# Feed-forward tiles: the down product one tile behind gate and up in place of two

## The chip, the cores and the metric

One core of a Trainium2 chip runs the whole program. TensorE (PE) multiplies, with its weight loads shown apart as PEld; VectorE (DVE), ScalarE (ACT) and GpSimd (POOL) work on elements; SyncE (SP) issues most of the DMAs. The metric is the device time of one execution in microseconds (us), the median of some runs. Lower is better.

## The reference, cut to what matters

2048 tokens (8 sequences of 256) of width 512 go through two layers. Each layer is a half-weighted feed-forward block, an attention block, and a second half-weighted feed-forward block. The change touches the four feed-forward blocks alone:

```python
# layer 0 (ternary weights, scales ag, au, ad); layer 1 has low-rank additions to its weights
gate = einsum('bsh,ih->bsi', x, Wg) * ag
up   = einsum('bsh,ih->bsi', x, Wu) * au
h    = silu(gate) * up
out  = einsum('bsi,hi->bsh', h, Wd) * ad

x = x + 0.5 * L0_ffn(layernorm(x))
x = x + L0_attn(layernorm(x))
x = x + 0.5 * L0_ffn(layernorm(x))
x = x + 0.5 * L1_ffn(layernorm(x))
x = x + L1_attn(layernorm(x))
x = x + 0.5 * L1_ffn(layernorm(x))
```

The hidden width is 1376. All of it is float32.

## The kernel before

**Stages.** The program runs in phases: the first feed-forward block (one chain with the weights of layer 0), a merge that adds the low-rank products to the weights of layer 1, the first attention, a second chain of two feed-forward blocks (layer 0, then layer 1), the second attention, and a third chain with the weights of layer 1. The tokens x stay in on-chip memory throughout.

**Tiling.** A block handles the 2048 tokens in `NG` = 4 groups of 512 (`GROUP`), each of four token tiles. The hidden width is cut into `NM` = 11 tiles m of 128 (the last has 96). Matrices are held as a high and a low part, and each product is the sum of three matmuls (`PASSES`: high by high, high by low, low by high).

**TensorE's order** is written out by hand in `ffn_tensor`. `gate_up(g, n, m)` (line 204) makes gate and up of hidden tile m for the 512 tokens of a group: 2 x 4 x 3 = 24 matmuls of 128x512 into PSUM banks 0 and 1 for even m, 2 and 3 for odd m. `down(g, n, m)` (line 215) multiplies hidden tile m with its rows of the down matrix for four token tiles: 4 x 3 = 12 matmuls, which accumulate over m in banks 4 to 7. `transposes(g, half)` (line 191) turns two normalised token tiles of the next group by 8 matmuls: half 0 into banks 2 and 3, half 1 into banks 0 and 1. `group` puts these in order; `LAG` says how many tiles `down` stays behind `gate_up`, and `HR = LAG + 1` is the number of hidden tiles kept in the ring `hT`. A chain's last group has no successor, so it runs no transposes.

**What each step waits for.** Semaphores join the engines. ScalarE makes silu of gate (L262); VectorE multiplies with up (L317, semaphore `h`); ScalarE copies that as the high part into slot m mod `HR` of the ring (L264, `h_hi`); VectorE subtracts for the low part (L320, `h_lo`). `down` waits for `h_lo` of its tile, and down tile 0 also for the residual of the group before (`acc_free`). `gate_up` of tile m waits until hidden tile m - 2 has left its PSUM banks.

**The next group's tokens.** VectorE takes the token statistics after hidden tile 4, aggregates after tile 5, and normalises half 0 (two operations, L298) after tile 8. Half 1 is normalised after tile 10, into the same two buffers `xn`, so it waits until the transposes of half 0 are done (`t_done`). ScalarE copies each half of the transposed tokens as the high part (L251), VectorE subtracts for the low part (L306), and the next group's first gate tile waits for both halves (`x_lo`). Then VectorE adds the residual from banks 4 to 7 to x (L327, L329 in layer 0; L331 in layer 1), each token tile as its last down product is done.

**Weights.** SyncE loads weight tiles through two staging buffers, and GpSimd splits them into high and low parts (L164, L166), in the first group of a chain, and again at the change of layer within the second chain. There a tile's split waits until its old weights have been used by the last group of the old layer (`down_done` for tile m, `acc_done` for the last tile). GpSimd also computes the reciprocal deviations for normalising (`rstd`).

Of the kernel before, what the change touches and what calls it, by code (L numbers as in the profile page):

```python
# [20 lines left out]
NM = -(-INTER // P)  # L21
GT = 4
GROUP = GT * P
NG = TOK // GROUP
LAG = 2
HR = LAG + 1


# [4 lines left out]
def width(m):  # L33

    return min(P, INTER - m * P)
# [147 lines left out]
def ffn_tensor(pe, s, M, C, ps, first, layers):  # L183


    def transposes(g, half):
        bank = 2 - 2 * half
        pe.wait_ge(s.xn, GT * g + 2 * half + 2)
        for t in range(2):
            for k in range(KD):  # L190
                last = pe.transpose(ps[:, bank + t, k * P:(k + 1) * P], M.xn[:, t, k * P:(k + 1) * P], C.ident[:, :])  # L191
        last.then_inc(s.t_done, 1)

    def gate_up(g, n, m):
        if m == 0:
            pe.wait_ge(s.x_lo, 2 * g + 2)
        if m >= 2:
            pe.wait_ge(s.h, NM * g + m - 1)
        pe.wait_ge(s.w_split, (n * NM + m) * 3 + 2)
        for i, (w, done) in enumerate(((M.gate, s.gate_done), (M.up, s.up_done))):  # L200
            for k in range(KD):
                c = m * D + k * width(m)
                for q, (a, b) in enumerate(PASSES):
                    last = pe.matmul(ps[0:width(m), 2 * (m % 2) + i, :], w[a][:, c:c + width(m)], M.xT[b][:, k, :],  # L204
                                     start=(k == 0 and q == 0), stop=(k == KD - 1 and q == 2))
            last.then_inc(done, 1)

    def down(g, n, m):
        if m == 0:
            pe.wait_ge(s.acc_free, GT * g + GT)  # L210
        pe.wait_ge(s.w_split, (n * NM + m) * 3 + 3)
        pe.wait_ge(s.h_lo, NM * g + m + 1)
        for t in range(GT):
            for q, (a, b) in enumerate(PASSES):
                last = pe.matmul(ps[:, 4 + t, :], M.hT[a][0:width(m), m % HR, t * P:(t + 1) * P],  # L215
                                 M.down[b][0:width(m), m, :], start=(m == 0 and q == 0),
                                 stop=(m == NM - 1 and q == 2))
            if m == NM - 1:
                last.then_inc(s.acc_done, 1)
            elif t == GT - 1:  # L220
                last.then_inc(s.down_done, 1)

    def group(g, n, more):
        for m in range(NM):
            gate_up(g, n, m)
            if m >= LAG:
                down(g, n, m - LAG)
        if more:
            pe.wait_ge(s.h, NM * g + NM - 1)
            transposes(g + 1, 0)  # L230
        down(g, n, NM - 2)
        if more:
            pe.wait_ge(s.h, NM * g + NM)
            transposes(g + 1, 1)
        down(g, n, NM - 1)

    transposes(first * NG, 0)
    transposes(first * NG, 1)
    for n in range(first, first + len(layers)):
        with pe.Fori(0, NG - 1) as i:  # L240
            group(n * NG + i, n, True)
        group(n * NG + NG - 1, n, n + 1 < first + len(layers))
# [1424 lines left out]
```

## Time and profile before

| | |
|---|---|
| median of 3 runs (lowest to highest) | 2431.59 us (2431.41 to 2432.36) |
| the profiled execution | 2431.89 us |
| its span, first to last instruction | 2430.1 us |
| mean granted TensorE clock | 0.965 |
| busy: TensorE, VectorE, ScalarE, GpSimd | 94%, 42%, 30%, 30% |

Busy shares are of the span. The granted clock is given as a share of 2.4 GHz; its two levels are 1.00 and 0.50. Matmuls overlap in the pipeline: a matmul of 128x512 is listed with 0.39 us, while the next one begins some 0.23 us after it, so starts are compared with starts. "x8" in a timeline row means eight instructions merged into one row. A bracket gives the time that the engine stood idle just before, and whom it waited for.

### The profile page before, as it was taken

The numbers are of one execution on the slowest core, as the hardware profiler recorded it, in microseconds if no ns is written. First come the engines' busy times: TensorE is split into PE (matmuls) and PEld (weight loads), VectorE is DVE, ScalarE is ACT, GpSimd is POOL, SyncE is SP. The second block draws the span as 40 slices with busy tenths as digits, with TensorE's granted clock in tenths as the row PEclk, the third lists the DMA queues.
The fourth block names the chain that finished last, engine by engine and source line by source line (L and its number), as shares of the span: only waits on it lengthen the run. The fifth ranks groups of instructions, "written<-read, shape, count | busy, mean of one in ns | idle before, by whom it ended". The sixth has DMA issues, their size and how long they took to land.

```text
span 2430.1 us, 36038 instructions
## 1 busy us (share of the span) xinstructions
PE 2283.9 (94%) x13942; PEld 1891.2 (78%) x13942; DVE 1025.7 (42%) x2547; ACT 726.9 (30%) x1564; POOL 730.5 (30%) x634
## 2 busy tenths in 40 slices
PE   6999997889999699999999999969999997999999
PEld 5888886778888578888888888857778785888887
DVE  2323324245665533233242222168777774232221
ACT  1112110044554312121111111137666663111111
POOL 6500002334344382000730000026666665700000
PEclk9999997599999889999999999979999998999999
DMA  5200004600000031000310000020000001300000
GB/s 160 58 0 0 0 1 142 226 1 1 1 0 1 14 106 34 0 0 0 91 40 1 0 0 0 1 74 2 2 3 2 2 2 39 102 18 15 2 18 18
DMA packets 40362, 71.43 MB, mean 29 GB/s; under 512 B 5776, under 2 KB 7568, under 8 KB 40240
## 3 DMA queue, kind: packets, MB, share of 16 engines
q1 hardware_dynamic: 29216, 49.70, 6.9%
q10 hardware_dynamic: 11024, 20.06, 2.3%
q8 instruction: 82, 1.34, 0.2%
q14 instruction: 40, 0.33, 0.0%
HBM read 57.09 MB, written 12.65 MB: 29 GB/s over the span
## 4 chain that ended last, share of the span: by engine, by line
PE 84%; DVE 6%; issue 4%; ACT 2%; POOL 2%; DMA 1%; SPq 0%; DVEq 0%; POOLq 0%; ACTq 0%
PE ps L204 40%; PE ps L215 19%; PE ps L536 6%; PE ps L1061 3%; PE ps L1099 3%; PE ps L1084 2%; PE ps L1115 2%; PE ps L1453 2%; PE ps L1070 2%; PE ps L191 1%; PE ps L1132 1%; POOL sb_a_p L511 1%; DVE sb_a_p L1290 1%; PE ps L1450 1%; DVE sb_a_sums L831 1%
## 5 line engine op out<-in xcount | busy, mean ns | idle before, releaser
L204 PE MATMUL ps<-sb_ffn_xT_hi,sb_ffn_gate_hi 128*128 128x512 f32 (+1 forms) x704 | 277.2, 394 | 7.1 <-DVE sb_ffn_xT_lo L306 7.1
L204 PE MATMUL ps<-sb_ffn_xT_lo,sb_ffn_gate_hi 128*128 128x512 f32 (+1 forms) x704 | 276.4, 393 | 0.0
L204 PE MATMUL ps<-sb_ffn_xT_hi,sb_ffn_gate_lo 128*128 128x512 f32 (+1 forms) x704 | 276.4, 393 | 0.0
L215 PE MATMUL ps<-sb_ffn_down_hi,sb_ffn_hT_hi 128*128 128x512 f32 (+1 forms) x704 | 276.2, 392 | 0.0
L204 PE MATMUL ps<-sb_ffn_xT_lo,sb_ffn_up_hi 128*128 128x512 f32 (+1 forms) x704 | 274.3, 390 | 0.0
L204 PE MATMUL ps<-sb_ffn_xT_hi,sb_ffn_up_hi 128*128 128x512 f32 (+1 forms) x704 | 274.2, 390 | 0.0
L204 PE MATMUL ps<-sb_ffn_xT_hi,sb_ffn_up_lo 128*128 128x512 f32 (+1 forms) x704 | 274.2, 389 | 0.0
L215 PE MATMUL ps<-sb_ffn_down_hi,sb_ffn_hT_lo 128*128 128x512 f32 (+1 forms) x704 | 274.1, 389 | 0.0
L215 PE MATMUL ps<-sb_ffn_down_lo,sb_ffn_hT_hi 128*128 128x512 f32 (+1 forms) x704 | 274.1, 389 | 0.0
L264 ACT ACTIVATE sb_ffn_hT_hi<-sb_ffn_act 128x512 fp32r<-128x512 f32 (+1 forms) x176 | 111.2, 632 | 516.7 <-DVE sb_ffn_act L317 516.7
L317 DVE SCALAR_TENSOR_TENSOR sb_ffn_act<-ps,sb_ffn_act 128x512 f32<-128x512 f32 (+1 forms) x88 | 60.8, 691 | 446.7 <-PE ps L204 446.7
L317 DVE SCALAR_TENSOR_TENSOR sb_ffn_act<-ps,sb_ffn_au,sb_ffn_act 128x512 f32<-128x512 f32 (+1 forms) x88 | 66.0, 751 | 414.9 <-PE ps L204 414.9
L146 POOL TENSOR_SCALAR sb_ffn_var_eps<-sb_ffn_mv 128x4 f32<-128x4 f32 x16 | 3.2, 197 | 731.3 <-DVE sb_ffn_mv L289 731.0
L1022 POOL TENSOR_TENSOR sb_a_p<-sb_a_p,sb_a_recip 128x512 f32<-128x512 f32 (+1 forms) x128 | 185.1, 1467 | 0.4 <-DVE sb_a_recip L1305 0.3
L320 DVE TENSOR_TENSOR sb_ffn_hT_lo<-sb_ffn_act,sb_ffn_hT_hi 128x512 fp32r<-128x512 f32 (+1 forms) x176 | 131.3, 746 | 122.8 <-ACT sb_ffn_hT_hi L264 122.8
L204 PEld LDWEIGHTS ps<-sb_ffn_xT_hi,sb_ffn_gate_hi 128*128 128x128 f32 (+1 forms) x704 | 131.8, 187 | 38.3 <-DVE sb_ffn_xT_lo L306 8.3
L204 PEld LDWEIGHTS ps<-sb_ffn_xT_hi,sb_ffn_gate_lo 128*128 128x128 f32 (+1 forms) x704 | 131.8, 187 | 30.1
L204 PEld LDWEIGHTS ps<-sb_ffn_xT_lo,sb_ffn_gate_hi 128*128 128x128 f32 (+1 forms) x704 | 132.0, 187 | 29.5
L204 PEld LDWEIGHTS ps<-sb_ffn_xT_lo,sb_ffn_up_hi 128*128 128x128 f32 (+1 forms) x704 | 130.6, 186 | 29.6
L215 PEld LDWEIGHTS ps<-sb_ffn_down_hi,sb_ffn_hT_lo 128*128 128x128 f32 (+1 forms) x704 | 132.1, 188 | 27.5
L204 PEld LDWEIGHTS ps<-sb_ffn_xT_hi,sb_ffn_up_hi 128*128 128x128 f32 (+1 forms) x704 | 130.6, 186 | 29.5
L215 PEld LDWEIGHTS ps<-sb_ffn_down_hi,sb_ffn_hT_hi 128*128 128x128 f32 (+1 forms) x704 | 132.2, 188 | 27.3
(174 smaller groups left out, 4598.9 us busy)
## 6 DMA issues: line engine op xcount, KB each, us to landing
sb_ffn_stage<-in_L_gate SPq DMA_DIRECT2D x20, 256.0 KB, 2.7
sb_ffn_stage<-in_L_up SPq DMA_DIRECT2D x20, 256.0 KB, 2.7
sb_ffn_stage<-in_L_down SPq DMA_DIRECT2D x20, 256.0 KB, 2.6
sb_ffn_stage<-merged_gate SPq DMA_DIRECT2D x20, 256.0 KB, 2.7
sb_ffn_stage<-merged_up SPq DMA_DIRECT2D x20, 256.0 KB, 2.6
sb_ffn_stage<-merged_down SPq DMA_DIRECT2D x20, 256.0 KB, 2.6
sb_a_p<-in_a_w SPq DMA_DIRECT2D x18, 256.0 KB, 5.7
out<-sb_x SPq DMA_DIRECT2D x4, 1024.0 KB, 4.3
```

Source lines behind the costliest of these rows:

```text
L204: last = pe.matmul(ps[0:width(m), 2 * (m % 2) + i, :], w[a][:, c:c + width(m)], M.xT[b][:, k, :], start=(k == 0 and q == 0), stop=(k == KD ...
L215: last = pe.matmul(ps[:, 4 + t, :], M.hT[a][0:width(m), m % HR, t * P:(t + 1) * P], M.down[b][0:width(m), m, :], start=(m == 0 and q == 0) ...
L264: act.activation(M.hT[0][0:r, m % HR, :], M.act[0:r, m % 2, :], ACT.Copy).then_inc(s.h_hi, 1)
L317: dve.scalar_tensor_tensor(out=a, in0=ps[0:r, 2 * (m % 2) + 1, :], scalar=scale, in1=a, op0=ALU.mult, op1=ALU.mult).then_inc(s.h, 1)
L320: dve.tensor_tensor(M.hT[1][0:r, m % HR, :], a, f32(M.hT[0][0:r, m % HR, :]), ALU.subtract).then_inc(s.h_lo, 1)
L536: last = pe.matmul(out, left(a), right(b), start=(j == 0 and q == 0), stop=(j == n - 1 and q == 2))
L1022: pool.tensor_tensor(rows_of(n, u), rows_of(n, u), per_head(M.recip, u, n), ALU.mult).then_inc(s.p, 1)
L1061: last = pe.matmul(ps[:, 7, n * SEQ:(n + 1) * SEQ], M.w[w][a][:, k, t * P:(t + 1) * P], M.xT[b][:, k, :], start=(k == 0 and q == 0), stop= ...
L1070: last = pe.matmul(ps[:, 7, t * SEQ:(t + 1) * SEQ], M.xT[a][:, k, t * P:(t + 1) * P], M.w["wv"][b][:, k, h * SEQ:(h + 1) * SEQ], start=(k ...
L1084: last = pe.matmul(ps[:, j, qt * P:(2 * qt + 1) * P], M.q[rows, t % 2, e, qt * P:(qt + 1) * P], M.k[rows, t % 2, 0:(qt + 1) * P], start=Tr ...
L1099: last = pe.transpose(ps[:, 4 + (3 * u + n) % 2, j * P:(j + 1) * P], M.p[:, u % PBUFS, j, n * P:(n + 1) * P], C.ident[:, :])
L1115: last = pe.matmul(ps[2 * HD1 * j:2 * HD1 * (j + 1), 6, kt * P:SEQ], M.vx[:, kt, UH * t + j, 2 * HD1 * e:2 * HD1 * (e + 1)], pT[:, u % 2, ...
```

## The change

The down product follows one tile behind gate and up. `LAG` goes from 2 to 1, and with it the ring of hidden tiles from three slots to two. The loop in `group` then issues the down tiles 0 to 9 itself, so the one between the two halves of the token transposes is removed from there, and one down tile (10) is left behind the transposes:

```diff
-LAG = 2
+LAG = 1
 HR = LAG + 1
...
     def group(g, n, more):
         for m in range(NM):
             gate_up(g, n, m)
             if m >= LAG:
                 down(g, n, m - LAG)
         if more:
             pe.wait_ge(s.h, NM * g + NM - 1)
             transposes(g + 1, 0)
-        down(g, n, NM - 2)
         if more:
             pe.wait_ge(s.h, NM * g + NM)
             transposes(g + 1, 1)
         down(g, n, NM - 1)
```

Everything else is as it was: the instructions, their shapes and their counts, and the order on every engine but TensorE.

## Rows read from the trace of the kernel before

**Rows 1.** The page, engine totals and the granted clock in 40 slices
```profile
PE 2283.9 (94%) x13942; PEld 1891.2 (78%) x13942; DVE 1025.7 (42%) x2547; ACT 726.9 (30%) x1564; POOL 730.5 (30%) x634
...
PEclk9999997599999889999999999979999998999999
```

**Rows 2.** Waits of TensorE: line, releaser, us in total, times, longest
```profile
PE ps L191 <- DVE sb_ffn_xn L298: 41.5, 6, 16.5
...
PE ps L204 <- DVE sb_ffn_xT_lo L306: 7.1, 3, 2.4
```

**Rows 3.** One group: stretch, its us; PE, PEld, DVE, ACT, POOL busy; clock; DMA
```profile
118.70:210.40 91.70, 91.70 (x413) 75.36 (x412) 28.09 (x45) 17.88 (x25) 1.21 (x2) 1.00 0.00 0
```

**Rows 4.** Chain that ended last, in order of time: start, length, work
```profile
186.71 5.44 PE ps L204 x24
194.87 5.56 PE ps L204 x24
```

**Rows 5.** Timeline of all engines at a group's end: start, length, instruction
```profile
201.99 0.69 DVE L320 TENSOR_TENSOR sb_ffn_hT_lo<-sb_ffn_act,sb_ffn_hT_hi 96x512 fp32r<-96x512 f32 x1 [0.70 <-ACT sb_ffn_hT_hi L264]
...
202.78 1.02 PEld L191 LDWEIGHTS ps<-sb_ident,sb_ffn_xn 128*128 128x128 f32 x8
203.01 1.03 PE L191 MATMUL ps<-sb_ident,sb_ffn_xn 128*128 128x128 f32 x8
...
203.80 0.48 PE L215 MATMUL ps<-sb_ffn_down_hi,sb_ffn_hT_hi 128*128 128x512 f32 x1
...
204.08 1.00 DVE L298 TENSOR_SCALAR sb_ffn_xn<-sb_x,sb_ffn_mv,sb_ffn_rstd 128x512 f32 x2 [1.41 <-PE ps L191]
...
206.62 1.03 PE L191 MATMUL ps<-sb_ident,sb_ffn_xn 128*128 128x128 f32 x8
...
207.41 0.47 PE L215 MATMUL ps<-sb_ffn_down_hi,sb_ffn_hT_hi 96*128 96x512 f32 x1
...
207.69 1.02 ACT L251 ACTIVATE sb_ffn_xT_hi<-ps 128x1024 fp32r<-128x1024 f32 x1 [2.58 <-PE ps L191]
...
208.75 1.23 DVE L306 TENSOR_TENSOR sb_ffn_xT_lo<-ps,sb_ffn_xT_hi 128x1024 fp32r<-128x1024 f32 x1 [2.38 <-ACT sb_ffn_xT_hi L251]
...
210.22 0.39 PE L204 MATMUL ps<-sb_ffn_xT_hi,sb_ffn_gate_hi 128*128 128x512 f32 x1
```

**Rows 6.** Timeline of VectorE: the last operation of the residual
```profile
215.07 0.69 DVE L329 TENSOR_TENSOR sb_x<-ps,sb_x 128x512 f32 x1
```

**Rows 7.** Timeline of all engines at the second chain's start
```profile
853.74 1.36 DVE L298 TENSOR_SCALAR sb_ffn_xn<-sb_x,sb_ffn_mv,sb_ffn_rstd 128x512 f32<-128x512 f32 x2 [2.06 <-PE ps L191]
...
855.16 1.57 PEld L191 LDWEIGHTS ps<-sb_ident,sb_ffn_xn 128*128 128x128 f32 x8 [1.85 <-DVE sb_ffn_xn L298]
```

**Rows 8.** Busy time of VectorE's normalising (L298) alone, at two group ends
```profile
203.70:207.10 3.40, 1.00 (x2) 1.00 0.00 0
...
1221.40:1224.80 3.40, 2.29 (x2) 1.00 0.18 49
```

**Rows 9.** Timeline of TensorE, two waits in the second attention
```profile
1632.62 0.94 PE L1084 MATMUL ps<-sb_a_k,sb_a_q 32*128 32x128 f32 x16 [1.74 <-DVE sb_a_mx L1290]
...
1657.20 0.66 PE L1099 MATMUL ps<-sb_ident,sb_a_p 128*128 128x128 f32 x4
1658.94 1.09 PE L1099 MATMUL ps<-sb_ident,sb_a_p 128*128 128x128 f32 x8 [1.08 <-POOL sb_a_p L1022]
```

**Rows 10.** Busy time and granted clock, behind the waits and at a chain's start
```profile
1634.20:1637.60 3.40, 3.40 (x18) 3.40 (x17) 3.20 (x15) 1.50 (x6) 3.40 (x4) 0.51 0.00 0
1660.40:1664.00 3.60, 3.60 (x50) 2.90 (x50) 3.57 (x20) 3.49 (x12) 3.60 (x4) 1.00 0.02 5
851.70:859.40 7.70, 3.94 (x16) 3.14 (x16) 3.67 (x4) 3.24 (x3) 6.05 (x7) 0.50 0.41 105
```

**Rows 11.** Timelines of GpSimd and TensorE in the first group
```profile
35.27 1.29 POOL L166 TENSOR_TENSOR sb_ffn_up_lo<-sb_ffn_stage,sb_ffn_up_hi 128x512 fp32r<-128x512 f32 x1
...
37.72 0.39 PE L204 MATMUL ps<-sb_ffn_xT_hi,sb_ffn_gate_hi 128*128 128x512 f32 x1
```

## The prediction, made before the changed kernel ran

> **What bounds the kernel now.** I read the page first: TensorE is busy 94% of the span, and its granted clock is near full in almost every slice [rows 1]. So within the feed-forward stages the question is only whether TensorE ever stands still. The list of TensorE's waits says that it does so at the start of a chain (the transposes wait for the normalised tokens, 41.5 us in 6 waits over all; the first gate tile waits for the token parts, 7.1 us in 3), and no row there names the hidden tiles [rows 2]. A window over one whole group shows 91.70 us busy of 91.70 at a granted clock of 1.00 [rows 3]. A feed-forward group is therefore pure TensorE time: whatever is put between two of its instructions as an empty stretch is added to the end of the kernel in full, and whatever is only reordered costs nothing.
>
> The unit prices come from the chain of work. A gate-and-up tile is 24 matmuls in 5.44 us, and the next one begins 8.16 us after it (186.71 to 194.87), so a down tile is 8.16 - 5.44 = 2.72 us [rows 4].
>
> **The loop of eleven tiles: no cost.** Gate and up tile m is followed by down tile m - 1 in place of m - 2. The wait that moves is the one on the low half of hidden tile m - 1. For the last tile, up ends near 203.01 - 2.72 = 200.3, as one down tile lies between it and the transposes at 203.01; the low half is done at 201.99 + 0.69 = 202.68 [rows 5], so some 2.4 us after up. In the new loop 2.72 us of down tile m - 2 and 5.44 us of gate and up tile m lie between, 8.16 us in all, and 5.7 us of slack are left. The ring of two is safe in time by program order: the copy into slot m mod 2 waits for up tile m, which TensorE issues behind down tile m - 2. Down tile 0 now comes after two gate-and-up tiles (10.88 us) and not three (16.32 us). It needs the residual of the group before: that ends at 215.07 + 0.69 = 215.76 [rows 6], 5.5 us after the group's first matmul at 210.22 [rows 5], which leaves over 5 us. Gate tile 2 waits for hidden tile 0, which down tile 0 ahead of it has already needed. Token statistics and the first half's normalising on VectorE sit behind the same hidden tiles as before. Where they delay a hidden tile they eat of the 5.7 us, so I cost them at nothing; without that cover each microsecond would be one per group.
>
> **The end of a group with a successor: the cost.** Before, the order is gate/up 10, down 8, first transposes, down 9, second transposes, down 10. After, it is gate/up 10, down 9, first transposes, second transposes, down 10: the work is the same, but nothing lies between the transposes any more. The second half's tokens are normalised into the two buffers that the first transposes read, so VectorE starts only when these are done. The trace gives the whole chain [rows 5]: first transposes from 203.01, VectorE released at 204.08, its two operations take 1.00 us, to 205.08. Before, down tile 9 runs from 203.80 beside this and the second transposes start at 206.62, long after the tokens are there: the stall is hidden by down tile 9. At a chain's start the same wait is open, and there the load for the transposes is issued at 855.16, 0.06 us behind the end of VectorE's work at 853.74 + 1.36 = 855.10 [rows 7]. So the load comes at 205.14. Its first weights are not hidden behind a running matmul: eight loads take 1.02 us [rows 5], about 0.13 for the one ahead of the first matmul, which gives 205.28. From first to second transposes that is 2.27 us, against 3.61 before. The down tile that leaves this place is paid in the loop with 2.72. Net: 2.27 + 2.72 - 3.61 = **1.38 us for each group**.
>
> Bounds for that term: with the load wholly hidden it is 1.25. If the 0.10 us that a down tile costs more between transposes (206.62 - 203.80 = 2.82 against 2.72) doesn't come back it is 1.48. I take 1.38, as an idle array has nothing to hide a load behind.
>
> What is late next? The second transposes, ScalarE's copy and VectorE's subtraction lead to the next gate tile: 206.62, 207.69, 208.75, and 208.75 + 1.23 = 209.98, ahead of 210.22 [rows 5]. This chain hangs on the second transposes alone, takes as long as transposes and down tile 10 together (3.60 us), and moves with them. VectorE finishes the first half's subtraction 1.2 us after 205.1 and is free before ScalarE's second copy ends, so it adds nothing. SyncE and its DMAs, and the queue of GpSimd, keep their order.
>
> How often: four groups in the first chain, eight in the second, four in the third, 16 groups, of which three have no successor in their chain. So 13 places. In 12 the normalising takes 1.00 or 1.01 us as in the first row of [rows 8]. In the one at the change of layer (1221.40 to 1224.80) it takes 2.29, because GpSimd is splitting the next layer's weights at that moment. This splitting is released by a down tile of the old layer, the last one ahead of the first transposes, both before (tile 8) and after (tile 9), so the overlap remains. There the term is 1.38 + 1.29 = 2.67.
>
> **The clock.** The idle stretch at the 12 places lies between the modelled end of the first transposes (203.01 + 1.03 = 204.04) and 205.14: 1.10 us. The nearest row is a wait of 1.08 us with transposes on both sides [rows 9], and the stretch behind it is granted 1.00 [rows 10]. So I take no loss there. At the change of layer the idle stretch is about 1.10 + 1.29 = 2.4 us, longer than the 1.74 us wait [rows 9] behind which 3.4 us ran at a granted 0.51 [rows 10], that is at 1.2 GHz, which cost half of it, 1.7 us. I add these 1.7 once; the other bound is nothing.
>
> A rule of the Trainium skill speaks against this change (TensorE: Matmul & The Clock Gate, "Part 4: PE-mode transpose"): transposes do not count as busy for the clock in the way that matmuls do. By it the two blocks of transposes would stand beside the 1.10 us as further idle time. In the trace, 16 transposes at a chain's start leave the clock at 0.50 [rows 10], which agrees; the 1.08 us wait between transposes that kept 1.00 speaks against. What it would make of the time is the first rival.
>
> **Chain ends: nothing.** In three groups there is no transpose: gate/up 10, down 9, down 10, where before down 8 also came between. Down 10 needs its hidden tile 2.72 us after up, and has it at 202.68 against a load due at 202.78 [rows 5], some 0.1 us ahead: 0 to 0.1 us each, taken as 0. The residual and the output hang on down 10 as before.
>
> **Sum.** 12 x 1.38 = 16.6; 2.7 at the change of layer; 1.7 of clock: 20.9 us. The profiled execution is 2431.89 us (span 2430.1, 1.8 around it), 0.3 over the median of 2431.59 and within the spread of the three runs, so the sum holds for the median too: 2431.6 + 20.9 = **2452.5 us**, slower by 0.86%.
>
> **Rivals.**
> - The clock falls at every place. If transposes don't hold the clock up, about 3 us with no matmul in them lie in front of each down 10, and each of the 13 places costs 1.7 us: 12 x 1.7 = 20.4 more, 2473 us; 2463 if half of them. For it: the 1.74 us wait that did lower the clock, and the 0.50 at a chain's start. Against: the 1.08 us row [rows 9, 10].
> - Not slower: the weights pace TensorE in the first group of each layer. If GpSimd's splits were what the gate tiles wait for, one down tile fewer would remain behind the last gate tile (2.72 us at three chain starts), and at the change of layer nine down tiles would release their weights 5.44 us earlier: 13.6 us back. Against the low end of the stalls and no clock loss (12 x 1.25 + 2.5 = 17.5), 2435.5 us is left, within the bound of "same". It decides where a split ends after TensorE is ready. The trace has the split of up tile 2 done at 35.27 + 1.29 = 36.56, and its gate tile starts at 37.72 [rows 11], 1.2 us later; in the new order that tile comes another 2.72 us later. TensorE's waits name no split in these stages [rows 2]. So very unlikely.
> - The stall is hidden after all, as if VectorE had the second half ready early: 2431.6. Its operands' buffers are read by the first transposes, and VectorE idles 1.41 us ahead of its start [rows 5], waiting for just that. Hardly possible.
>
> **How the numbers follow.** Forecast (stalls exposed, clock lost at no more than a few places) 0.76, by itself 2448 to 2455; clock at about half of the places or more 0.16; weights as the pace 0.03; stall hidden 0.03; slower for another reason 0.02. The range: the low end is the stalls at their low bound with no clock loss, 2431.6 + 17.5 = 2449, less 2 us for an error of the reading, 2447; the high end takes in seven places with the clock lost, 2464. Beyond these lie the all-places case and the two unlikely rivals. A difference of 0.2%, 4.9 us, is about what a measurement of this kernel can tell from no change: slower 0.93, same 0.05, faster 0.02.
>
> **What would show it.** Right: 13 new idle rows of the second transposes, released by the normalised tokens, about 1.1 us each by the profile's ends and one near 2.4; the group's window 93.1 us in place of 91.7; no idle ahead of any down tile; a granted clock of 1.00 behind all but the longest. Wrong: waits of down tiles on the hidden tile's low half inside the loop, half-clock stretches behind the transposes, or a next gate tile that starts more than 3.6 us behind the second transposes.

## The result and the profile after

The changed kernel takes 2447.76 us (median of 4 runs, 2444.35 to 2449.50) against 2431.76 us for the kernel before: a ratio of 1.0064, 95% interval 1.0046 to 1.0081. It is 16.0 us slower by the medians; 20.9 were forecast. Two repeats on other chips gave 1.0068 (1.0055 to 1.0081) and 1.0060 (1.0046 to 1.0074). A ratio rests on all the runs, so it can differ a little from the quotient of the two medians. The profiled execution took 2444.35 us, with a span of 2442.6.

The page of the changed kernel, the lines that answer to [rows 1]:

```profile
PE 2281.1 (93%) x13942; PEld 1886.2 (77%) x13942; DVE 1022.3 (42%) x2547; ACT 727.0 (30%) x1564; POOL 730.2 (30%) x634
...
PEclk9999997699999899999999999989999998999999
```

TensorE is still busy nearly all the time, with the same count of instructions. Line numbers up to L230 are unchanged, those behind are one lower (L297 is L298 of before). The waits of TensorE, against [rows 2]:

```profile
PE ps L191 <- DVE sb_ffn_xn L297: 57.4, 19, 16.6
...
PE ps L204 <- DVE sb_ffn_xT_lo L305: 7.1, 3, 2.4
```

The transposes' wait on normalised tokens has gone from 6 times and 41.5 us to 19 times and 57.4 us: 13 new waits, 15.9 us. The first gate tile's wait is unchanged, and no row of the list names a hidden tile or a down tile. Where the 13 waits stand, by the timeline of a group's end (against [rows 5]):

```profile
206.05 1.03 PE L191 MATMUL ps<-sb_ident,sb_ffn_xn 128*128 128x128 f32 x8
...
207.12 1.00 DVE L297 TENSOR_SCALAR sb_ffn_xn<-sb_x,sb_ffn_mv,sb_ffn_rstd 128x512 f32 x2 [1.41 <-PE ps L191]
...
208.18 0.86 PEld L191 LDWEIGHTS ps<-sb_ident,sb_ffn_xn 128*128 128x128 f32 x8 [1.34 <-DVE sb_ffn_xn L297]
208.18 1.09 PE L191 MATMUL ps<-sb_ident,sb_ffn_xn 128*128 128x128 f32 x8 [1.10 <-DVE sb_ffn_xn L297]
...
209.03 0.48 PE L215 MATMUL ps<-sb_ffn_down_hi,sb_ffn_hT_hi 96*128 96x512 f32 x1
...
209.31 1.02 ACT L250 ACTIVATE sb_ffn_xT_hi<-ps 128x1024 fp32r<-128x1024 f32 x1 [1.16 <-PE ps L191]
...
210.36 1.22 DVE L305 TENSOR_TENSOR sb_ffn_xT_lo<-ps,sb_ffn_xT_hi 128x1024 fp32r<-128x1024 f32 x1 [0.96 <-ACT sb_ffn_xT_hi L250]
...
211.86 0.40 PE L204 MATMUL ps<-sb_ffn_xT_hi,sb_ffn_gate_hi 128*128 128x512 f32 x1
```

The first transposes start at 206.05 and the second at 208.18, with 1.10 us idle ahead of them. VectorE's two operations take 1.00 us from 207.12, and nothing else is left between. Behind them the chain to the next gate tile goes as before. Windows of one group (against [rows 3]), of both sides of that stall, and of the change of layer:

```profile
212.00:305.00 93.00, 91.91 (x414) 75.34 (x413) 28.09 (x45) 16.59 (x24) 1.21 (x2) 1.00 0.00 0
205.50:209.00 3.50, 2.40 (x20) 1.99 (x18) 2.04 (x4) 1.02 (x1) 0.00 (x0) 1.00 0.00 0
209.00:212.50 3.50, 3.50 (x18) 2.91 (x17) 2.38 (x4) 2.31 (x2) 0.00 (x0) 1.00 0.00 0
1229.00:1232.60 3.60, 1.15 (x12) 0.94 (x10) 3.29 (x3) 1.02 (x1) 3.43 (x4) 1.00 0.25 70
1232.60:1236.00 3.40, 3.40 (x10) 2.67 (x9) 2.13 (x4) 1.02 (x1) 1.99 (x3) 0.50 0.25 71
1236.00:1239.40 3.40, 3.40 (x16) 2.78 (x15) 3.33 (x6) 0.00 (x0) 2.01 (x3) 1.00 0.19 58
```

A group takes 93.0 us with 91.9 busy; before it was 91.70 of 91.70. The clock is at 1.00 on both sides of the common stall. At the change of layer it is lost behind the stall, for 3.4 us at 0.50, and is then back. The timeline there:

```profile
1229.26 1.27 POOL L166 TENSOR_TENSOR sb_ffn_gate_lo<-sb_ffn_stage,sb_ffn_gate_hi 128x512 fp32r<-128x512 f32 x1
...
1229.31 2.26 DVE L297 TENSOR_SCALAR sb_ffn_xn<-sb_x,sb_ffn_mv,sb_ffn_rstd 128x512 f32<-128x512 f32 x2 [1.41 <-PE ps L191]
1230.50 0.79 POOL L164 TENSOR_SCALAR sb_ffn_up_hi<-sb_ffn_stage 128x512 fp32r<-128x512 f32 x1
...
1231.71 1.12 PE L191 MATMUL ps<-sb_ident,sb_ffn_xn 128*128 128x128 f32 x8 [2.45 <-DVE sb_ffn_xn L297]
```

GpSimd splits a weight tile (1229.26, 1230.50) while VectorE normalises, and that takes 2.26 us; the second transposes stand idle for 2.45 us.

To compare whole traces I add up the steps from one group's first gate matmul to the next one's. "Inner" are the ten such steps that begin behind a chain's first group, "first" the three that begin with it; "attention" are the two steps from a chain's last group across the attention to the next chain's first. Three traces of each kernel, in us, with the mean granted clock of each execution:

| trace | inner (10) | of it at the change of layer | first (3) | attention (2) | span | clock |
|---|---|---|---|---|---|---|
| before | 917.1 | 91.8 | 281.5 | 1111.5 | 2430.1 | 0.965 |
| before, again | 917.2 | 91.7 | 281.9 | 1106.8 | 2425.8 | 0.967 |
| before, third | 917.5 | 91.8 | 281.2 | 1110.4 | 2429.2 | 0.965 |
| changed | 933.2 | 95.9 | 284.3 | 1105.0 | 2442.6 | 0.968 |
| changed, again | 933.2 | 95.9 | 285.3 | 1103.3 | 2442.0 | 0.968 |
| changed, third | 931.5 | 94.3 | 286.1 | 1104.9 | 2442.8 | 0.966 |

Where the time came from: an inner group without the change of layer went from 91.71 to 93.03 us, 1.32 us more. Over the means of three traces the inner steps cost 15.4 us and the first ones 3.7, together 19.1, and the attention phases, in which no instruction was changed, gave 5.2 back. That leaves 13.9, and the spans differ by 14.1.

### The profile page after: what moved, and what is told of

The parts are those of the page before. It is cut to its first block, busy times and chain, and to the rows that moved or that the text cites. A ratio compares the mean times of both kernels' runs of the same rounds, so it can differ in the third digit from the quotient of the medians.

```text
span 2442.6 us, 35930 instructions
## 1 busy us (share of the span) xinstructions
PE 2281.1 (93%) x13942; PEld 1886.2 (77%) x13942; DVE 1022.3 (42%) x2547; ACT 727.0 (30%) x1564; POOL 730.2 (30%) x634
## 4 chain that ended last, share of the span: by engine, by line
PE 84%; DVE 7%; issue 4%; POOL 2%; ACT 2%; DMA 1%; SPq 0%; DVEq 0%; POOLq 0%; ACTq 0%
PE ps L204 40%; PE ps L215 19%; PE ps L535 6%; PE ps L1060 3%; PE ps L1098 3%; PE ps L1083 2%; PE ps L1114 2%; PE ps L1452 2%; PE ps L191 2%; PE ps L1069 2%; PE ps L1131 1%; POOL sb_a_p L510 1%; DVE sb_ffn_xn L297 1%; DVE sb_a_p L1289 1%; PE ps L1449 1%
## 5 line engine op out<-in xcount | busy, mean ns | idle before, releaser
L261 ACT ACTIVATE sb_ffn_act<-ps,sb_ffn_ag 128x512 f32<-128x512 f32 (+1 forms) x88 | 60.7, 690 | 325.7 <-PE ps L204 325.7
L215 PEld LDWEIGHTS ps<-sb_ffn_down_lo,sb_ffn_hT_hi 128*128 128x128 f32 (+1 forms) x704 | 132.6, 188 | 27.2
```

The lines of the kernel that those rows point to most:

```text
L261: act.activation(M.act[0:r, m % 2, :], ps[0:r, 2 * (m % 2), :], ACT.Silu, scale=scale).then_inc(s.silu, 1)
```

## The experiments

The theory is that the whole cost is the open wait of the second transposes for tokens that are normalised only when the first transposes are done. The rivals are that the shorter lag and the smaller ring cost something by themselves, and that the clock is what costs.

**Lag of one, cover kept.** In the changed kernel, the last down tile of the loop goes back between the transposes.

```diff
         for m in range(NM):
             gate_up(g, n, m)
-            if m >= LAG:
+            if LAG <= m < NM - 1:
                 down(g, n, m - LAG)
...
             transposes(g + 1, 0)
+        down(g, n, NM - 2)
         if more:
```

> Lag of one tile and ring of two as in the change, but down tile 9 stays between the two halves of the token transposes (order at a group's end: gate/up 10, first transposes, down 9, second transposes, down 10). Theory 'stall' (the cost is the open wait of the second transposes for the second half's tokens): down tile 9 covers VectorE's normalising again, which ends some 3.5 us behind up tile 10 while the second transposes are due some 3.6 us behind it; groups of 91.7 to 91.9 us, 2432 to 2435 us in all. Rival 'lag' (a down tile only one tile behind its hidden tile costs by itself): groups of 93 us, 2444 to 2450 us, as the changed kernel.

Measured 2426.72 us against 2430.01 for the kernel before on this chip, a ratio of 0.9990 (0.9981 to 0.9998), with inner groups of 91.66 to 91.68 us. It is below the 2432 to 2435 us of the theory, and by more than the shorter groups explain; the attention phases, below, differ by some us from trace to trace. The timeline at a group's end:

```profile
202.19 1.03 PE L191 MATMUL ps<-sb_ident,sb_ffn_xn 128*128 128x128 f32 x8
...
203.90 0.69 DVE L320 TENSOR_TENSOR sb_ffn_hT_lo<-sb_ffn_act,sb_ffn_hT_hi 96x512 fp32r<-96x512 f32 x1 [0.70 <-ACT sb_ffn_hT_hi L264]
...
204.51 1.00 DVE L298 TENSOR_SCALAR sb_ffn_xn<-sb_x,sb_ffn_mv,sb_ffn_rstd 128x512 f32 x2
...
205.80 1.03 PE L191 MATMUL ps<-sb_ident,sb_ffn_xn 128*128 128x128 f32 x8
```

The first transposes come straight behind up tile 10. VectorE still has that hidden tile's low half to do (to 204.59) and ends the tokens at 205.51, 0.3 us ahead of the second transposes at 205.80, with no idle time in front of them. So the lag of one and the ring of two cost nothing; if anything a group is 0.04 us shorter. The rival "lag" falls.

**Lag of two, cover taken away.** The kernel before, with its down tile 9 moved ahead of the first transposes.

```diff
+        down(g, n, NM - 2)
         if more:
             pe.wait_ge(s.h, NM * g + NM - 1)
             transposes(g + 1, 0)
-        down(g, n, NM - 2)
         if more:
```

> Lag of two and ring of three as before, but down tile 9 is moved ahead of the first transposes, so that the two halves stand side by side (gate/up 10, down 8, down 9, first transposes, second transposes, down 10). Theory 'stall': the second transposes wait 1.1 us by the profile's ends in 12 places, about 2.4 at the change of layer; groups of 93.0 us, 2444 to 2450 us, as the changed kernel. Rival 'lag': groups of 91.7 us, 2432 us.

Measured 2443.74 us, a ratio of 1.0061 (1.0049 to 1.0073), where the changed kernel on the same chip has 1.0068: its cost without its lag.

```profile
206.22 1.03 PE L191 MATMUL ps<-sb_ident,sb_ffn_xn 128*128 128x128 f32 x8
...
207.29 1.00 DVE L298 TENSOR_SCALAR sb_ffn_xn<-sb_x,sb_ffn_mv,sb_ffn_rstd 128x512 f32 x2 [4.13 <-PE ps L191]
...
208.35 1.09 PE L191 MATMUL ps<-sb_ident,sb_ffn_xn 128*128 128x128 f32 x8 [1.10 <-DVE sb_ffn_xn L298]
```

The same 2.13 us from first to second transposes, the same 1.10 us idle, and inner groups of 93.0 us. Only the change of layer came out otherwise: 93.25 us in place of some 95.9, as GpSimd happened to overlap VectorE there by a part only (the idle time was 1.37 us), and no clock was lost.

**Four token buffers.** The changed kernel; both halves are normalised behind hidden tile 8, into buffers of their own.

```diff
-    M.xn = mem.put(f"{tag}_xn", [P, 2, D])
+    M.xn = mem.put(f"{tag}_xn", [P, GT, D])
...
-                last = pe.transpose(..., M.xn[:, t, ...], ...)
+                last = pe.transpose(..., M.xn[:, 2 * half + t, ...], ...)
...
-        else:
-            dve.wait_ge(s.t_done, 2 * g + 1)
...
-            dve.tensor_scalar(M.xn[:, t % 2, :], X(xg, t), ...)
+            dve.tensor_scalar(M.xn[:, t, :], X(xg, t), ...)
...
             if m == NM - 1 and next_xg is not None:
-                normalise(g + 1, next_xg, 1)
                 token_rests(g + 1)
             if m == NM - 3 and next_xg is not None:
                 normalise(g + 1, next_xg, 0)
+                normalise(g + 1, next_xg, 1)
```

> The changed kernel with four buffers for normalised tokens in place of two: the second half is normalised together with the first, behind hidden tile 8, and no longer waits for the first transposes. Theory 'stall through the buffers': the 1.1 us wait of the second transposes is gone; what is late next is ScalarE's two copies of 1.02 us and VectorE's two subtractions of 1.23 us in a row, which lead from the first transposes to the next gate tile in about 4.9 us against 4.4 us of transposes and down tile 10, so 0.3 to 0.5 us idle ahead of the next gate tile; groups of 92.0 to 92.2 us, 2436 to 2438 us, and no half clock at the change of layer. Rival (the tokens are late for another reason, or the stall is in the switch between transposes): groups of 93 us, 2444 to 2450 us.

Measured 2423.37 us, a ratio of 0.9980 (0.9971 to 0.9989): lower than expected, and lower than the kernel before.

```profile
204.40 1.91 PE L191 MATMUL ps<-sb_ident,sb_ffn_xn 128*128 128x128 f32 x16
205.47 1.94 ACT L250 ACTIVATE sb_ffn_xT_hi<-ps 128x1024 fp32r<-128x1024 f32 x2 [2.12 <-PE ps L191]
...
206.52 2.36 DVE L303 TENSOR_TENSOR sb_ffn_xT_lo<-ps,sb_ffn_xT_hi 128x1024 fp32r<-128x1024 f32 x2 [2.46 <-ACT sb_ffn_xT_hi L250]
...
208.93 0.19 PEld L204 LDWEIGHTS ps<-sb_ffn_xT_hi,sb_ffn_gate_hi 128*128 128x128 f32 x1 [0.33 <-DVE sb_ffn_xT_lo L303]
```

All 16 transposes run in one row; the stall is gone although they stand side by side, so the two shared buffers are its cause. (The edit also moves the second half's normalising two hidden tiles forward. In the changed kernel VectorE stood idle for 1.41 us there, waiting for the first transposes, so it was the buffers that held it and not its place in the order.) What is late next is as expected, ScalarE's and VectorE's two operations in a row, but the load of the next gate tile waits only 0.33 us, hidden in part by the matmul before it: groups of 91.85 us, 0.14 over the kernel before, where 0.3 to 0.5 were expected. A gain that I had left out is the start of a chain, where from the first transposes to the first gate matmul 6.79, 6.50 and 6.35 us pass in the three chains, against 7.38, 7.76 and 7.71 in the first trace of the kernel before: 3.2 us together. The 13 places take 1.8 us of it back (13 x 0.14). That leaves 1.4 of the 6.6 us by which this kernel's median lies under the kernel before. In its trace the rest is in the attention phases, whose differences are taken up below.

**All down tiles first.** The changed kernel with down tile 10, too, ahead of the transposes: the wait is not only open, the way to the next gate tile is open as well.

```diff
+        down(g, n, NM - 1)
         if more:
             pe.wait_ge(s.h, NM * g + NM - 1)
             transposes(g + 1, 0)
...
             transposes(g + 1, 1)
-        down(g, n, NM - 1)
```

> The changed kernel with down tile 10, too, ahead of both halves of the token transposes, so that nothing covers the way from the second transposes to the next gate tile (ScalarE's copy, VectorE's subtraction). From the first matmul of the second transposes to the next gate matmul that way takes 3.60 us in the trace of before, of which 0.79 are the transposes; 2.8 us more are open at 13 places: groups of 95.8 us. Theory 'exposed chain, transposes hold the clock': no half clock in most places, 2481 to 2487 us. Rival 'transposes don't hold the clock': a stretch of about 5.9 us (transposes, 1.1 us idle, transposes, 2.6 us idle) has no other matmul in it, the clock is at its lower level behind every place and costs about 1.7 us each, groups of 97.5 us, 2502 to 2510 us. A middle: the 2.6 us idle stretch alone lowers the clock, as 1.74 us did in the attention, at some places and not at others.

Measured 2500.91 us against 2427.84, a ratio of 1.0291 (1.0272 to 1.0309). The timeline at a group's end, and windows behind two such places:

```profile
215.80 1.09 PE L191 MATMUL ps<-sb_ident,sb_ffn_xn 128*128 128x128 f32 x8 [1.10 <-DVE sb_ffn_xn L297]
...
217.99 1.23 DVE L305 TENSOR_TENSOR sb_ffn_xT_lo<-ps,sb_ffn_xT_hi 128x1024 fp32r<-128x1024 f32 x1 [0.97 <-ACT sb_ffn_xT_hi L250]
...
219.27 0.80 PE L204 MATMUL ps<-sb_ffn_xT_hi,sb_ffn_gate_hi 128*128 128x512 f32 x1 [2.37 <-DVE sb_ffn_xT_lo L305]
```

```profile
218.50:225.30 6.80, 6.03 (x14) 4.79 (x15) 5.90 (x9) 1.26 (x2) 0.00 (x0) 0.50 0.00 0
225.40:229.00 3.60, 3.60 (x17) 2.99 (x16) 0.75 (x1) 0.36 (x2) 0.00 (x0) 1.00 0.00 0
1462.50:1466.00 3.50, 3.17 (x14) 2.63 (x15) 2.67 (x5) 0.11 (x1) 0.00 (x0) 1.00 0.00 0
```

The time is nearer to the rival's forecast (2502 to 2510 us) than to the theory's (2481 to 2487). The second idle stretch is 2.37 us. The one group that began with the clock at 1.00 (1462.50) took 95.67 us, 4.0 over 91.7, as worked out; the others, with half-clock stretches behind 12 of the 13 places, took 97.1 to 98.6. Down tile 10 alone thus hides 2.6 us per place (95.67 against 93.03). The run doesn't separate the two clock theories, since the 2.37 us of idle time is itself longer than the 1.74 us behind which the clock was lower in [rows 9].

**GpSimd's split waits.** The changed kernel; at the change of layer, the split of weight tile 9 starts only behind the second transposes.

```diff
             u = (n * NM + m) * 3 + i
+            if n > first and m == NM - 2 and i == 0:
+                pool.wait_ge(s.t_done, 2 * n * NG + 2)
```

> The changed kernel; at the change of layer GpSimd's split of weight tile 9 waits until the second transposes are done, so GpSimd rests while VectorE normalises. Theory 'the longer stall there is GpSimd beside VectorE': the two operations take 1.0 to 1.2 us in place of 2.26, the idle stretch is 1.1 to 1.3 us, no half clock follows, and the group that ends there takes 93.0 to 93.2 us in place of 95.9; about 2.8 us less than the changed kernel in all, 2440 to 2446 us. Rival (something else at the change of layer): 95.9 us stay. Against delaying the split: tile 9 is needed some 75 us later, so nothing should wait for it.

Measured 2441.90 us, a ratio of 1.0054 (1.0041 to 1.0067). The timeline at the change of layer (line numbers are two higher in this kernel):

```profile
1229.43 1.00 DVE L299 TENSOR_SCALAR sb_ffn_xn<-sb_x,sb_ffn_mv,sb_ffn_rstd 128x512 f32<-128x512 f32 x2 [1.41 <-PE ps L193]
...
1230.58 1.06 PE L193 MATMUL ps<-sb_ident,sb_ffn_xn 128*128 128x128 f32 x8 [1.19 <-DVE sb_ffn_xn L299]
...
1231.74 0.62 POOL L166 TENSOR_SCALAR sb_ffn_gate_hi<-sb_ffn_stage 128x512 fp32r<-128x512 f32 x1 [4.74 <-PE ps L193]
```

VectorE takes 1.00 us, the idle time is 1.19 us, the clock stays, and the step at the change of layer is 93.10 us in place of 95.9. GpSimd beside VectorE was the reason for the longer stall there. The 2.8 us show in the step; by the totals, whose intervals overlap, they can't be told.

**Cover and buffers together.** The first experiment with the four buffers of the third.

> Lag one and ring of two, down tile 9 between the two halves of the transposes, and four buffers for normalised tokens (both halves normalised behind hidden tile 8). Theory: inside a chain nothing is open, groups of 91.66 to 91.7 us as with the cover alone; at the three chain starts the second half no longer waits for the first transposes, which brings the first gate tile 0.9 us forward each, as with four buffers alone. 13 x 0.19 us less than with four buffers and the transposes side by side: 2420 to 2426 us, below the kernel before. Rival: the four buffers move something else (token statistics, banks), and it is no faster than the cover alone (2426 to 2427 us).

Measured 2423.42 us against 2427.84, a ratio of 0.9979 (0.9968 to 0.9990), with inner groups of 91.67 to 91.70 us. The timeline of TensorE at the second chain's start:

```profile
849.79 1.97 PE L191 MATMUL ps<-sb_ident,sb_ffn_xn 128*128 128x128 f32 x8 [13.70 <-DVE sb_ffn_xn L296]
...
851.95 1.97 PE L191 MATMUL ps<-sb_ident,sb_ffn_xn 128*128 128x128 f32 x8 [0.19 <-DVE sb_ffn_xn L296]
...
856.29 0.79 PE L204 MATMUL ps<-sb_ffn_xT_hi,sb_ffn_gate_hi 128*128 128x512 f32 x1 [2.37 <-DVE sb_ffn_xT_lo L304]
```

From the first transposes to the first gate matmul 6.50 us pass. Before, it was 859.50 - 851.74 = 7.76 us in the trace of [rows 7]: the second transposes wait 0.19 us in place of 1.46. At the first chain's start it is 6.79 us in place of 7.38, at the third 6.51 in place of 7.71. The three starts give some 3 us of the 4.4 us by which this kernel is faster than the one before. As four buffers alone did as well (2423.37), the cover adds nothing that the totals can show, although its groups are 0.16 us shorter.

The third chain's start also bears on the rival of the prediction in which transposes don't hold the clock:

```profile
2041.92 1.97 PE L191 MATMUL ps<-sb_ident,sb_ffn_xn 128*128 128x128 f32 x8 [7.31 <-DVE sb_ffn_xn L296]
2044.09 1.97 PE L191 MATMUL ps<-sb_ident,sb_ffn_xn 128*128 128x128 f32 x8 [0.20 <-DVE sb_ffn_xn L296]
2048.43 0.50 PE L204 MATMUL ps<-sb_ffn_xT_hi,sb_ffn_gate_hi 128*128 128x512 f32 x1 [2.37 <-DVE sb_ffn_xT_lo L304]
```

```profile
2041.90:2046.00 4.10, 3.88 (x16) 3.13 (x16) 3.15 (x3) 1.02 (x1) 3.38 (x4) 0.50 0.43 128
2046.10:2049.40 3.30, 0.97 (x4) 0.84 (x5) 1.32 (x2) 2.30 (x2) 2.52 (x4) 1.00 0.29 79
```

TensorE was idle for 7.31 us, then ran 16 transposes and nothing else, and with the last of them the granted clock rose from 0.50 to 1.00, ahead of the first gate matmul. The two kernels with four buffers have four such starts behind an attention, and the clock rose so at three of them; at the one of 849.79 above it stayed at 0.50. So transposes that stand nearly side by side, 0.2 us idle between the halves, can raise the clock. In [rows 10], where it stayed at 0.50, TensorE was idle for 1.46 us between the halves.

**The same kernels again.** Four runs without an edit asked why 16 us were measured and not 20.9.

> The changed kernel once more, for a second trace and its spread. Theory: the groups repeat to 0.1 us (93.0, and 95.9 at the change of layer), and the 5 us between its executions lie in the attention phases, where the lengths of the half-clock stretches differ. Rival: the spread lies in the feed-forward groups, whose places lose the clock in some executions and not in others (1.7 us each).

> The kernel before once more, for a second trace beside its times on this chip. Theory: groups of 91.7 us as before; the two attention phases with the chain starts (557.6 and 553.9 us from the last group's start of one chain to the first of the next) differ from the first trace by some us with the half-clock stretches, as they do between the two traces of the changed kernel (549.9 and 548.2 us for the second). Rival: they repeat to 0.2 us, and the changed order itself shortens them.

> The kernel before, for a third trace. In the two traces so far the groups inside the chains repeat (917.1 and 917.2 us for ten of them) and the two attention phases with the chain starts take 1111.5 and 1106.8 us. Theory 'chance': these phases vary by some us from execution to execution, between about 1102 and 1112 us, for the kernel before and the changed one alike. Rival 'shift': the kernel before has longer attention phases than the changed one in every trace, 1107 us or more.

> The changed kernel, for a third trace, beside the kernel before on the same chip. The groups inside the chains: 933.2 us for the ten, as in both traces so far. Theory 'chance': the two attention phases with the chain starts fall anywhere between 1102 and 1112 us, and with more executions the difference of the medians approaches the 20 us that the stalls make. Rival 'shift': they stay at 1103 to 1105 us, some 4 us under the kernel before, and the difference of the medians stays at 14 to 16 us.

They gave 2444.27 us against 2430.01; 2428.61 against 2427.84; 2428.48 and 2443.91 against 2429.86. The last two are the kernel before and the changed one on one chip: 15.4 us apart. The traces are in the table above. Common groups repeat to 0.1 us, with one exception that speaks for the clock: at the change of layer the changed kernel took 95.9, 95.9 and 94.3 us. The third trace behind that stall:

```profile
1228.00:1232.00 4.00, 1.56 (x13) 1.29 (x12) 2.86 (x3) 1.02 (x1) 3.45 (x4) 1.00 0.31 79
1232.00:1236.00 4.00, 4.00 (x22) 3.36 (x21) 2.79 (x4) 1.02 (x1) 2.44 (x3) 1.00 0.32 98
```

The idle time was the same (2.44 us), but the clock stayed at 1.00, and the step was 1.6 us shorter. So a stall of this length lowers the clock in some executions only.

The attention phases took 1106.8 to 1111.5 us in the kernel before and 1103.3 to 1105.0 in the changed one: "chance" would have let them mix, and the third pair kept apart, as "shift" expected. But the cover kernel, which has no stalls, has 1105.6, the kernel with the lag of two and no cover 1105.8, and the one with all down tiles first, which has the longest stalls, 1109.5. So the stalls are not shown to be the cause.

The granted clock of the traces shows in what the phases differ. In these two steps it stood at 0.50 for 160.3, 151.4 and 160.0 us in the kernel before and for 143.3, 141.5 and 150.4 us in the changed one, 12.2 us less in the mean. Half of that, 6.1 us, is an estimate of what it cost, as if TensorE had been busy throughout; the phases are 5.2 us shorter. One place can be followed: the wait of [rows 9] in the second attention, which is 1.74 or 1.75 us in all six traces. In the three of the kernel before 3.4 us at half clock stand behind it, in the three of the changed kernel none, as here in the first:

```profile
1644.91 0.94 PE L1083 MATMUL ps<-sb_a_k,sb_a_q 32*128 32x128 f32 x16 [1.75 <-DVE sb_a_mx L1289]
```

```profile
1646.50:1649.90 3.40, 3.25 (x29) 3.06 (x27) 3.33 (x16) 2.16 (x7) 3.40 (x4) 1.00 0.00 0
```

Two other kernels with the stalls (lag of two without cover, split waits) do show the half clock behind this wait, and so does one without them (four token buffers); the cover kernel doesn't. What decides whether the clock falls there stays open.

## Why the prediction was right, and where it missed

- **TensorE without a gap, so an idle stretch counts in full.** Held: 1.10 us of new idle time in a group by the modelled ends, and 1.32 us more per group by the starts.
- **The loop costs nothing.** Held, and shown by the cover kernel: no wait on a hidden tile appeared, and groups of 91.66 to 91.68 us.
- **1.38 us for each place.** This term was a little too large: measured 1.32. The 0.13 us for a load ahead of the first transpose didn't show: load and transpose are both listed at 208.18, 0.06 us behind VectorE's end. So from first to second transposes it is 2.13 us and not 2.27. From the second transposes to down tile 10 it is 0.85 (209.03 - 208.18) where the kernel before has 0.79; together 2.98 against 3.06. That also makes the next gate tile start 3.68 us behind the second transposes (211.86 - 208.18), 0.08 over the 3.6 that I had named as a sign of being wrong; no wait stands behind it.
- **2.67 us and 1.7 us of clock at the change of layer.** Measured 4.2 us in two traces and 2.6 in the third; the difference is the clock, 1.6 us, there twice in three. The mechanism (GpSimd beside VectorE) was undone in one run and went.
- **No clock lost at the other 12 places.** Held in all three traces: the first transposes, the stall and the second ones are 209.03 - 206.05 = 2.98 us without another matmul, and 1.00 is granted behind them each time. So the rival in which the clock falls at every place is out. One ground that the prediction gave for it, the 0.50 at a chain's start, doesn't carry it: with only 0.2 us idle between the halves of the 16 transposes the clock rose with the last of them at three starts of four. By the Trainium skill (TensorE: Matmul & The Clock Gate, "Part 4: PE-mode transpose") they would not count as busy in the way matmuls do; the rises from 0.50 to 1.00 on transposes alone differ from that, and the measurement decides. The other ground, the 1.74 us wait of [rows 9], lowered the clock in the traces of the kernel before and not in those of the changed one.
- **Chain ends cost nothing.** Held: the last group, from its first gate matmul to the end, took 96.0 us in five of the six traces of the two kernels and 96.1 in one.
- **The sum holds for the median.** This is the step that failed. I took everything outside the 13 places as fixed, because three runs of the kernel before agreed to 1 us. But the attention phases came out about 5 us shorter, and on other chips the kernel before itself spread from 2422.56 to 2435.16. The stalls cost 19.1 us by the three traces, close to the sum of 20.9; the measured difference was 14 to 16, less than the 17.5 that I had as the stalls' low bound. That the range of 2447 to 2464 held the time is in part luck: 2447.76 lies 0.8 us above its low end, which the 2 us taken off for an error of the reading had made, and on the two other chips the changed kernel's medians, 2444.27 and 2443.91, lie below it.

## What to carry to other kernels

When a hand-written order puts two dependent steps of one engine side by side, ask what lay between them: here a product of 2.72 us had covered a round trip over another engine through two shared buffers, and the lag and ring that the change names were free. The cure can be either the cover or the buffers, and the buffers also help where there is nothing to put between, at a chain's start. A sum of stalls from one trace predicts a difference only as well as the untouched stages repeat, so take a second trace of the kernel before to learn how far they do.

## What the runs showed that I had not expected

- Two executions of one kernel, with feed-forward groups equal to 0.1 us, differed by 4.7 us in the attention phases (1111.5 and 1106.8), where the clock stood at 0.50 for 160.3 and 151.4 us, and four runs of it on one chip that agree to 1 us don't show that.
- A stall of 2.44 or 2.45 us in front of the same instruction lowered TensorE's clock in two executions and left it at 1.00 in a third; the loss was 1.6 us each time. A wait of 1.74 or 1.75 us in the second attention did the same: half clock behind it in three traces of the kernel before, none in three of the changed one.
- Sixteen transposes with 0.2 us idle in their middle, and no other matmul beside them, raised the granted clock from 0.50 to 1.00 at three chain starts of four.
- VectorE's two normalising operations took 1.00 us alone, 1.19 with GpSimd's split overlapping for a part, and 2.26 with it alongside all the time.
